# A message-passing kernel on one core: ten picked tiles a slot instead of nine, part of the products on GpSimd, and thirteen tiles summed from two parts

## The diff under test

- Ten tiles of a slot are picked, 15 gathered.
- From slot 30 of the first layer and slot 16 of the others, GpSimd multiplies the rows of tiles 0 to 11 with their edge values: six tiles ahead of its tenth gather of the slot, and six ahead of the third gather of the next slot. Both waits for earlier gathers inside a slot go; each multiply waits for the gathers that it reads, which have a semaphore for the first six tiles and one for the rest. Before those slots VectorE multiplies these 12 tiles.
- VectorE multiplies the other 13 tiles, and these 13, not 7, are split into upper bits and rest. ScalarE copies the upper bits to `xparts` and, in four rounds of 468 columns, to PSUM; VectorE subtracts round r from there, after pick r of the next slot.
- The order of VectorE and ScalarE changes with this: the cut comes right behind the products, and ScalarE copies rows ahead of the last slot's lower sums. The transposes stand behind the fifth pick, not the fourth, and the messages behind the eighth, not the sixth.
- The split products have one buffer, the whole ones two. Transposed sums move to bank 0, and the buffers of the far case, which does not run with these inputs, share room with others.

```diff
-PICKED = 9
+PICKED = 10
 FETCHED = TILES - PICKED
 FOLD = 4
 FOLD_BITS = 2
 BANKS = 4
 SLOTS = 5
 PAIR = 2
-CUT = 7
+CUT = 13
+ROUNDS = 4
 QUAD = 4
-PARTS = (slice(0, 5), slice(5, 9))
+PARTS = (slice(0, 5), slice(5, 10))
 HALF = 5
 KEYS = 3
 TURNS = 3
-RESTS = (4, 12)
+BATCH = 6
+REST_LAST, REST_FIRST = 2, 9
+LEAD = (30, 16, 16)
...
-        xp = [sb(f"xp{i}", [P, TILES, D + FD]) for i in range(PAIR)]
+        WIDTH = D + FD
+        CUTS, WHOLES = CUT * WIDTH, (TILES - CUT) * WIDTH
+        ROUND = CUTS // ROUNDS
+        WHOLE, SPLIT = slice(0, TILES - CUT), slice(TILES - CUT, TILES)
+        FIRST, SECOND = slice(0, BATCH), slice(BATCH, 2 * BATCH)
+        assert WHOLE.stop == 2 * BATCH <= FETCHED and BATCH < REST_FIRST < FETCHED
+        assert CUTS % ROUNDS == 0 and ROUND <= 512
+        xbig = sb("xbig", [P, CUTS + PAIR * WHOLES])
+        xs = xbig[:, 0:CUTS].rearrange("p (a b) -> p a b", b=WIDTH)
+        xw = [xbig[:, CUTS + i * WHOLES:CUTS + (i + 1) * WHOLES].rearrange("p (a b) -> p a b", b=WIDTH)
+              for i in range(PAIR)]
+        x_far = xbig[:, 0:CUTS + WHOLES].rearrange("p (a b) -> p a b", b=WIDTH)
...
-        cut_room = sb("cut_room", [P, ROOM, SUB * NODE_P])
-        xcut = cut_room[:].rearrange("p a b -> p (a b)")[:, 0:CUT * (D + FD)].rearrange("p (a b) -> p a b", b=D + FD)
-        xparts = sb("xparts", [P, CUT, 2, D + FD], F32R)
+        cut_room = sb("cut_room", [P, max(CUTS, ROOM * SUB * NODE_P)])
+        xcut = cut_room[:, 0:CUTS]
+        xparts = sb("xparts", [P, 2, CUT, WIDTH], F32R)
...
-        p_zT, p_zxT = bank[1][:, 0:WIN], bank[1][0:D, WIN:2 * WIN]
+        Z_T = 2 * (D + FD)
+        assert Z_T + 2 * WIN <= 512
+        p_zT, p_zxT = bank[0][:, Z_T:Z_T + WIN], bank[0][0:D, Z_T + WIN:Z_T + 2 * WIN]
+        p_cut = bank[1][:, 0:ROUND]
...
+        LATER = FETCHED - BATCH
+
+        def early_to(layer, g):
+
+            return 2 * (sum(G - n for n in LEAD[:layer]) + max(0, g - LEAD[layer] + 1))
...
+                early = early_to(layer, (b - 1) * SLOTS + u) if b else early_to(layer - 1, G - SLOTS + u) if layer else 0
+                if early:
+                    sp.wait_ge(s_early, early)
...
+            def multiply(layer, g, here):
+
+                k = layer * G + g
+                u = g % SLOTS
+                pool.wait_ge(s_seg, k + CREDIT - 1)
+                nc.gpsimd.tensor_tensor(
+                    xw[k % PAIR][:, here, D:D + FD].rearrange("p j (f d) -> p j f d", d=D),
+                    xg[u][:, here, :].unsqueeze(2).to_broadcast([P, BATCH, F, D]),
+                    ea[u][:, here, :].unsqueeze(3).to_broadcast([P, BATCH, F, D]), ALU.mult).then_inc(s_early, 1)
+
+            def multiply_first(layer, g):
+
+                if g >= LEAD[layer]:
+                    pool.wait_ge(s_gfirst[g % SLOTS], (layer * BODIES + g // SLOTS + 1) * 16 * BATCH)
+                    multiply(layer, g, FIRST)
+
+            def multiply_second(layer, g):
+
+                if g >= LEAD[layer]:
+                    pool.wait_ge(s_gath[g % SLOTS], (layer * BODIES + g // SLOTS + 1) * 16 * LATER)
+                    multiply(layer, g, SECOND)
 
             def gather(layer):
 
@@ -438,12 +492,15 @@
                         pool.wait_ge(s_seg, layer * G + b * SLOTS + (u + 1))
                         apart(pool)
                         for j in range(FETCHED):
-                            if j in RESTS:
-                                pool.wait_ge(s_gath[u], (layer * BODIES + b) * (16 * FETCHED) + 16 * j)
+                            if j == REST_LAST:
+                                multiply_second(layer, b * SLOTS + u - 1)
+                            if j == REST_FIRST:
+                                multiply_first(layer, b * SLOTS + u)
                             pool.indirect_dma_start(
                                 out=xg[u][:, j, :], out_offset=None, in_=table[:, :],
                                 in_offset=bass.IndirectOffsetOnAxis(ap=idx[u][:, j:j + 1], axis=0),
-                            ).then_inc(s_gath[u], 16)
+                            ).then_inc(s_gfirst[u] if j < BATCH else s_gath[u], 16)
+                multiply_second(layer, G - 1)
...
+                    if lower_of is not None and t < ROUNDS:
+                        take_lower(lower_of, t)
...
-            def multiply(layer, b, u):
+            def multiply_split(layer, b, u):
 
                 k = layer * G + b * SLOTS + u
                 body = layer * BODIES + b
                 dve.wait_ge(s_ea, k + 1)
-                dve.wait_ge(s_gath[u], body * (16 * FETCHED) + 16 * FETCHED)
-
+                dve.wait_ge(s_gath[u], (body + 1) * 16 * LATER)
                 dve.wait_ge(s_xg, k * 2 + 2)
-                dve.wait_ge(s_seg, k + CREDIT - 1)
-                products(xp[k % PAIR], xg[u][:], p_ea[k % PAIR]).then_inc(s_prod, 1)
-
-            def cut_upper(layer, b, u):
+                if k:
+                    dve.wait_ge(s_lower, ROUNDS * k)
+                products(xs, xg[u][:, SPLIT, :], p_ea[k % PAIR][:, SPLIT, :]).then_inc(s_first_prod, 1)
+
+            def multiply_whole(layer, b, u):
 
                 k = layer * G + b * SLOTS + u
-                dve.wait_ge(s_xc, k + 1)
-                dve.wait_ge(s_prod, k + (1 + CREDIT))
-                nc.vector.tensor_scalar(xcut.bitcast(I32), xp[k % PAIR][:, 0:CUT, :].bitcast(I32), -(1 << 12), None,
+                body = layer * BODIES + b
+                if b * SLOTS + u < LEAD[layer]:
+                    dve.wait_ge(s_gfirst[u], (body + 1) * 16 * BATCH)
+                    dve.wait_ge(s_seg, k + CREDIT - 1)
+                    products(xw[k % PAIR], xg[u][:, WHOLE, :], p_ea[k % PAIR][:, WHOLE, :]).then_inc(s_prod, 1)
+                else:
+                    dve.wait_ge(s_first_prod, k + 1)
+                    dve.sem_inc(s_prod, 1)
+
+            def cut_upper(k):
+
+                dve.wait_ge(s_xc, 2 * k + 1)
+                dve.wait_ge(s_first_prod, k + 1)
+                if k:
+                    dve.wait_ge(s_upper, k)
+                nc.vector.tensor_scalar(xcut.bitcast(I32), xbig[:, 0:CUTS].bitcast(I32), -(1 << 12), None,
                                         ALU.bitwise_and).then_inc(s_cut, 1)
 
-            def take_lower(layer, b, u):
-
-                k = layer * G + b * SLOTS + u
-                dve.wait_ge(s_cut, k + 1)
+            def take_lower(k, r):
+
+                here = slice(r * ROUND, (r + 1) * ROUND)
+                lower = xparts[:, 1, :, :].rearrange("p a b -> p (a b)")
+                dve.wait_ge(s_round, ROUNDS * k + r + 1)
                 dve.wait_ge(s_seg, k + CREDIT)
-                nc.vector.tensor_tensor(xparts[:, :, 1, :], xp[k % PAIR][:, 0:CUT, :], xcut,
-                                        ALU.subtract).then_inc(s_lower, 1)
+                nc.vector.tensor_tensor(lower[:, here], xbig[:, here], p_cut, ALU.subtract).then_inc(s_lower, 1)
...
-                        multiply(layer, b, u)
+                        k = layer * G + b * SLOTS + u
+                        multiply_split(layer, b, u)
+                        cut_upper(k)
+                        multiply_whole(layer, b, u)
                         if not (first and u == 0):
-                            join(layer * G + b * SLOTS + u - 1)
+                            join(k - 1)
                         if another:
                             copy_features(layer, b, u + 1)
-                            take_picks(layer, b, u + 1, 0)
-                        cut_upper(layer, b, u)
-                        take_lower(layer, b, u)
-                        if another:
+                            take_picks(layer, b, u + 1, 0, lower_of=k)
                             compare_targets(layer, b, u + 1)
                             take_picks(layer, b, u + 1, 1)
+                        else:
+                            for r in range(ROUNDS):
+                                take_lower(k, r)
...
-                nc.scalar.activation(xparts[:, :, 0, :], xcut, ACT.Copy).then_inc(s_upper, 1)
+                nc.scalar.activation(xparts[:, 0, :, :].rearrange("p a b -> p (a b)"), xcut, ACT.Copy)
+                for r in range(ROUNDS):
+                    if k + r:
+                        act.wait_ge(s_lower, ROUNDS * k + r)
+                    last = nc.scalar.activation(p_cut, xcut[:, r * ROUND:(r + 1) * ROUND], ACT.Copy)
+                    last.then_inc(s_round, 1)
+                act.wait_ge(s_round, ROUNDS * k + ROUNDS)
+                act.sem_inc(s_upper, 1)
...
-                act.wait_ge(s_gath[u], (layer * BODIES + b) * (16 * FETCHED) + 16 * FETCHED)
+                act.wait_ge(s_gath[u], (layer * BODIES + b + 1) * 16 * LATER)
                 act.wait_ge(s_xg, k * 2 + 2)
+                if k:
+                    act.wait_ge(s_lower, ROUNDS * k)
+                nc.scalar.activation(xs[:, :, 0:D], xg[u][:, SPLIT, :], ACT.Copy).then_inc(s_xc, 1)
+
+            def copy_other_rows(layer, b, u):
+
```

(114 more changed lines are left out.)

## The program it belongs to

```python
def _nnconv(x, src, dst, edge_attr, ew, eb, rw, rb):
    W = (edge_attr @ ew + eb).reshape(edge_attr.shape[0], x.shape[1], rw.shape[1])
    xj = x[src]
    msg = jnp.einsum('ei,eio->eo', xj, W)
    agg = jax.ops.segment_sum(msg, dst, num_segments=x.shape[0])
    return agg + x @ rw + rb
```

## The kernel as it stood

| | |
|---|---|
| time, median of 3 runs | 8961.84 us (8956.0 to 8966.26) |
| the profiled execution: time, span | 8960.99 us, 8959.2 us |
| granted TensorE clock, mean | 0.934 |
| PE busy | 7937.4 us (89%) |
| DVE busy | 6870.1 us (77%) |
| ACT busy | 5064.4 us (57%) |
| POOL busy | 5871.9 us (66%) |
| chain of waits, share of the span | POOL 61%, issue 26%, DMA 10%, PE 2% |

### Its profile

The page is one execution under the profiler, slowest core; times in us unless marked ns, Lnnn a source line. Parts: engine busy times, 40 slices in busy tenths (PEclk is TensorE's granted clock), DMA queues, the critical chain, the costliest instruction groups (busy, mean ns, idle before and its releaser), DMA issues.

```text
span 8959.2 us, 121782 instructions
## 1 busy us (share of the span) xinstructions
PE 7937.4 (89%) x44926; PEld 7421.2 (83%) x44926; DVE 6870.1 (77%) x7407; ACT 5064.4 (57%) x8079; POOL 5871.9 (66%) x6010
## 2 busy tenths in 40 slices
PE   7988988989888898988888888889888888888888
PEld 5988888888888688888888888869888888888887
DVE  6977777777777787777777777778777777777775
ACT  5655555555555565555555555556555555555554
POOL 5666666666666466666666666646666666666664
PEclk8999999999999799999999999979999999999998
DMA  4111111111111111111111111111111111111110
GB/s 42 27 25 25 23 25 25 23 25 25 23 25 24 23 26 25 24 24 25 23 25 25 23 25 25 23 23 26 24 25 25 23 25 25 23 25 25 23 25 18
DMA packets 497073, 219.21 MB, mean 24 GB/s; under 512 B 303728, under 2 KB 447728, under 8 KB 496478
## 3 DMA queue, kind: packets, MB, share of 16 engines
q1 hardware_dynamic: 271316, 159.98, 6.8%
q0 software_dynamic: 192000, 49.54, 5.7%
q10 hardware_dynamic: 33162, 1.89, 0.4%
HBM read 207.43 MB, written 3.49 MB: 24 GB/s over the span
## 4 chain that ended last, share of the span: by engine, by line
POOL 61%; issue 26%; DMA 10%; PE 2%; DVE 0%; POOLq 0%; ACT 0%; DVEq 0%; ACTq 0%
POOL xg L443 61%; DMA xg<-node_table,idx 10%; PE bank L1096 1%; PE bank L1108 0%; DMA node_table<-rows 0%; PE bank L994 0%; POOLq L305 0%; DVE xp L590 0%; DMA xp<-in_x 0%; PE bank L1038 0%; PE bank L991 0%; PE bank L1010 0%; PE bank L1011 0%; DVE rows L778 0%; DVE rows L779 0%
## 5 line engine op out<-in xcount | busy, mean ns | idle before, releaser
L443 POOL DMA_INDIRECT xg<-node_table,idx x6000 | 5871.1, 979 | 3008.5 <-issue 1644.6
L1038 PE MATMUL bank<-nodes,low_hot 128*128 128x400 f32 x27000 | 5436.8, 361 | 114.3 <-DVE spread L635 89.7
L1038 PEld LDWEIGHTS bank<-nodes,low_hot 128*128 128x128 f32 x27000 | 5199.6, 200 | 298.0 <-DVE spread L635 197.5
L590 DVE TENSOR_TENSOR xp<-xg,bank 128x3200 f32<-128x3200 f32 x375 | 1307.4, 3486 | 1375.5 <-DMA xg<-node_table,idx 1374.9
L877 ACT ACTIVATE distance<-key,low_id 128x640 bf16<-128x640 int16 (+1 forms) x3000 | 2074.9, 762 | 110.6 <-ACT low_hot L881 75.4
L881 ACT ACTIVATE low_hot<-distance,one 128x640 fp32r<-128x640 bf16 (+1 forms) x3000 | 2070.0, 761 | 0.0
L635 DVE TENSOR_TENSOR spread<-mask,bank 128x400 f32<-128x400 uint8 x3375 | 1716.7, 562 | 380.5 <-PE bank L1038 380.2
L994 PE MATMUL bank<-xp,hot 128*112 128x144 f32 x13500 | 1719.4, 286 | 0.0
L994 PEld LDWEIGHTS bank<-xp,hot 128*112 128x112 f32 x13500 | 1682.3, 177 | 0.0
L841 ACT ACTIVATE xparts<-cut_room 128x1008 fp32r<-128x1008 f32 x375 | 393.4, 1049 | 2089.1 <-DVE cut_room L659 2089.1
L640 DVE TENSOR_REDUCE xg<-spread 128x80 f32<-128x2000 f32 x750 | 1520.9, 2028 | 25.9
(11 more groups left out here) (104 smaller groups left out, 1586.6 us busy)
## 6 DMA issues: line engine op xcount, KB each, us to landing
key<-edge_keys SPq DMA_DIRECT2D x375, 288.0 KB
xg<-node_table,idx POOLq DMA_INDIRECT x6000
ea<-in_edge_attr SPq DMA_DIRECT2D x375, 64.0 KB
ea<-in_edge_attr SPq DMA_DIRECT2D x375, 36.0 KB
idx<-in_src SPq DMA_DIRECT2D x375, 8.0 KB
node_table<-rows SPq DMA_DIRECT2D x3, 781.2 KB
xp<-node_table SPq DMA_DIRECT2D x9, 192.0 KB
xp<-in_x SPq DMA_DIRECT2D x2, 781.2 KB
```

Of the source, the lines that this page charges most:

```text
L443: pool.indirect_dma_start(out=xg[u][:, j, :], out_offset=None, in_=table[:, :], in_offset=bass.IndirectOffsetOnAxis(ap=idx[u][:, j:j + 1], ...
L590: return nc.vector.tensor_tensor(buf[:, :, D:D + FD].rearrange("p j (f d) -> p j f d", d=D), xj, ef, ALU.mult)
L1038: last = nc.tensor.matmul(p_sel[t % BANKS], low_hot[:, f, t, :], nodes[i][:, f, :, :].rearrange("p d f -> p (d f)"), start=(f, i) == (0, 1 ...
```

## Measured

Run time went up by 1.6%.

| | before | after |
|---|---|---|
| time, median | 8962.27 us | 9107.0 us |
| ratio, 95% interval | | 1.016 (1.0149 to 1.0171) |
| profiled execution, span | 8959.2 us | 9117.2 us |
| TensorE clock, mean | 0.934 | 0.939 |

A forecast was written before the change was run, and what follows sets the result against it. The gathers on GpSimd were taken to bound the kernel at 23.18 us a slot; GpSimd's 22.7 and a second loop's 22.6 became 22.95 with jostling, and 375 x 22.95 = 8606 plus 266 gave 8870 us, range 8620 to 9180.

The forecast's parts named there:

- GpSimd's slot would shrink: GpSimd's time per slot: 23.18 us less 4.45 for gathers and stops, plus 4.0 for two multiplies, gives 22.7 us.
- the slow gather of 0.6 us a slot: On GpSimd: a gather slowed beside VectorE's subtraction with two SBUF inputs would probably go, saving 0.6 us a slot.
- a second loop: Through VectorE, TensorE and ScalarE by way of pick 9: would become as long as GpSimd's slot, about 22.6 us.
- the term for the tenth pick: In the second loop, on TensorE: the eight matmuls of pick 9 take 1.6 us.
- the term for the cut: In the second loop, on VectorE: the cut takes 1.25 us.
- two equal loops jostling: GpSimd's slot of 22.7 us and the second loop of about 22.6 disturb each other, so a slot was taken as 22.95.
- one slot time for all 375 slots: The whole run: 23.18 us a slot before, read between 3500 and 5800 us, and 22.95 after, each times 375.
- the 266 us left "outside" them: Time outside the slots: 8959 less 375 x 23.18, added unchanged to the forecast.
- The case put against it: On GpSimd: multiplies take 2.5 us each, its slot 24.3 us outside 62 early slots, about 9300 us; slower had chance 0.31.

## Looking back

### Why the prediction was wrong

The forecast was 8870 us, 1% faster; measured were 9107 us, 1.6% slower. The experiments ran on a second chip, where the kernel before took 9012 us and not 8962; the changed kernel was not run there.

**The main cause.** In the changed kernel every slot, early or late, goes round a loop over ScalarE, VectorE and TensorE of 22.4 to 24 us, 23.2 on the mean, which closes through the tenth pick: that pick needs the PSUM bank of the sixth, VectorE takes the sixth only after 3.06 us of one-hots, and ScalarE's second half of key comparisons waits for the tenth. With the one-hots moved behind the second half of the picks, and no work changed, a late slot took 22.31 us and not 23.19, and the kernel 8772.5 us (ratio 0.9735 to the kernel before, against 1.016 for the change). The gathers had bound the kernel before at 23.17 us a late slot, so the late slots are a draw (23.19); that the two bounds are so equal is chance. Its early slots had no such bound: on rows gathered ahead, 33 of 57 ran at about 19 us, and they now take 23.4. With nine picks and 16 gathers, all else as changed, they took 20.4, so most of this is the tenth pick. The early slots are 131 of the 158 us between the traces; the late slots are 8 us of it, and layer starts and ends about 19.

**Right: GpSimd's slot would shrink.** It was put at 22.7 us. With the loop opened GpSimd is the bound of the late slots, at 22.3 us. Two misses partly cancel in it. A multiply of 768 elements took 1505 ns (estimated 1.7 us), and the gap behind it 0.16 us (0.3 allowed), 0.7 us a slot less than forecast. But the slow gather of 0.6 us a slot, which was to go with the subtraction from SBUF, only moved: a gather that runs beside the longer cut took 1.68 us on the mean and not 0.94. The Trainium skill, page "GPSIMD Engine Reference", section 3.1, has 4497 ns for a two-input operation of 2048 elements, by proportion an estimate of 1.69 us for 768; the measured 1.51 us is less.

**Right: a second loop.** The forecast had a loop through the tenth pick at about 22.6 us. Its members and their order were as forecast, and in one traced slot of 23.76 us they add up: row copy 0.4, cut 1.2, upper copy 1.8, rounds 4.9, a pick taken 0.5, reduction 2.25, one-hots 2.9, a pick taken 0.5, the tenth pick's matmuls 3.05, comparisons 6.0 us: 23.5, the rest gaps. Late slots in which neither the tenth pick nor VectorE's cut (it masks the products to their upper bits) was long took 22.55 us, so the other terms were right. With GpSimd's multiplies left out, 3 us less work a slot, a late slot took 23.03 us, only 0.16 less: this loop binds and not GpSimd.

**Wrong: the term for the tenth pick.** Its eight matmuls were put at 1.6 us, the price at full clock. The loop itself makes TensorE idle ahead of them, 2.1 us on the mean, and after such a wait the granted clock can fall to 0.50: in 105 of 375 slots they took over 2.3 us, 2.89 on the mean and 3.05 in the traced one, and 2.09 us on the mean of the late slots. With twelve idle-filling matmuls in that gap they took 1.70 us. So the clock's part is about 0.4 us a slot. The kernel with the filler took 8967 us and 22.77 us a late slot; its cut was also 0.34 us shorter, and in every fourth slot the filler delayed the tenth pick.

**Wrong: the term for the cut.** It was put at 1.25 us and took 1.15 us beside a gather, but 1.97 where one of the new multiplies ran, 1.48 on the mean. The multiplies thus lengthened the loop from off it, by about 0.3 us in a late slot. These two terms explain why the late slots took 23.19 us and not 22.55. The forecast of 22.95 covered part of it only because it allowed 0.3 us for two equal loops jostling, which no run shows. Where it forecast a saving of 0.23 us in each of the 312 late slots, 8 us in all were lost: about 80 of the 247 us between the forecast and the profiled execution (9117 us).

**Wrong: one slot time for all 375 slots.** This was the larger miss. 23.18 us was read from a late stretch and taken for every slot, and the 266 us left "outside" them hid a fast start. The early slots of the kernel before took 21.1 us on the mean (57 of them), 33 of them about 19 us, as their rows were there. A bound by gathers does not hold while rows gathered ahead last, and a loop that holds always makes exactly those slots slower. Forecast were 57 x 0.23 = 13 us saved there, and 131 were lost: 144 of those 247 us. Layer starts and ends make up the remaining 20 or so. The trace of before had it: 10.5 slots between 200 and 400 us, 8.7 in later stretches, and TensorE busy for 199.72 of those 200 us, so a tenth pick (put at 1.5 us, with 0.5 saved on the sums) could only lengthen them, by those terms to about 20.2 us. With the one-hots moved they still took 22.15 us, for a reason that stays open.

**The case put against it missed too.** It let GpSimd's multiplies take 2.5 us each, which would have given 9300 us, outside the forecast's own range. They took 1.5, and the time still ended on the slower side, by the other loop.

**What the parts cost.** With nine picks and 16 gathers, all else as changed, early slots took 20.4 us and late ones 23.7: the tenth pick closes the loop, and without it GpSimd, which still makes its two multiplies, is slower than before. The rest of the change, the split of 13 tiles above all, adds about 1.4 us to an early slot (20.4 against 19), by these two traces; the split was not run by itself.

### What to carry to other kernels

When a change takes work off the bounding engine, follow the next loop round all engines, buffer reuse included, and count what its own waits do to TensorE's clock, and what the moved work does to the engines that it now runs beside. Here a buffer ring of four banks with ten users put 3 us of unrelated one-hots in the loop, and changing the order of two calls was worth about 4% (9107 to 8773 us). Do not price all iterations by a steady stretch: look at the first ones, where buffers filled ahead hide the bound, since a new loop costs most where the old bound did not hold. Two kernels with the same steady time can have different bounds: here 23.17 and 23.19 us a late slot, with early slots of 21.1 and 23.4. When an experiment gains what a theory says, look at what else moved with it.

### What the runs showed of the hardware

- Twelve matmuls whose result nobody reads, put into a recurrent idle gap of TensorE, made the kernel about 1.5% faster (9107 to 8967 us, on two chips; late slots 23.19 to 22.77). The granted clock from 3700 to 5700 us rose from 0.96 to 1.00, and the eight matmuls behind the gap took 1.70 us on the mean and not 2.12. A part of the gain is the cut, which fell clear of GpSimd's multiplies.
- After a wait of some 2 us ahead of the tenth pick the clock did not always fall: those eight matmuls took over 2.3 us in 105 of 375 slots, behind a mean wait of 2.77 us, and 1.82 us in the others, behind one of 1.84.
- VectorE's cut, a tensor-scalar operation of 1872 elements, took 1152 ns without GpSimd's multiplies and 1483 ns with them. In the kernel with the one-hots moved it took 1706 ns, since half of its cuts meet a multiply there, and these take 2.28 us. A cut that begins during a multiply ends 1.0 us behind it, in 145 of 146 cases of the changed kernel (0.99 to 1.14 us), whenever in the multiply it began, and the multiply keeps its 1.5 us. A gather that begins during a cut took 1.7 us on the mean instead of 0.94. The Trainium skill, page "SBUF — State Buffer", section "Who interferes with whom", says that such an operation can take both port pairs of VectorE and then blocks with GpSimd, whoever comes second; the longer cut and the longer gather are in keeping with that, though no run here shows the ports.
